# P's low half of a pair's second sequence: from GpSimd to VectorE

### Which function is being tuned?

```python
x = x + xattn(layernorm(x), ctx, ctx, mask)      # 16 sequences of 128 rows, 256 wide; 16 heads of 64
x = x + moe_ffn(layernorm(x))                    # 8 experts, the best 4 of each row

def xattn(qx, kx, vx, mask):
    q, k, v = (heads(t @ W.T + b) for ...)
    scores = where(mask == 0, -2**15 + 1, q @ k.T / sqrt(64))
    alpha = softmax(scores)
    return merge(alpha @ v) @ WO.T + WO_b
def moe_ffn(x):
    weights, ids = top_k(softmax(x @ router_w), 4)
    ...                                          # gelu(x @ up[e]) @ down[e], weighted sum over ids
```

### What does the change do?

The low half of P of the second sequence (b = 1) is subtracted by VectorE, in its program order just ahead of the read-out of V's low half (`proj_read_out(*ahead, 2)`); that of the first sequence stays with GpSimd. The one semaphore `p_split` becomes two, one for each sequence.

```diff
-        p_hi_done, p_split = sem("p_hi_done"), sem("p_split")
+        p_hi_done, p_split = sem("p_hi_done"), [sem(f"p_split{b}") for b in range(2)]
 ...
-                    sp.wait_ge(p_split, 2 * n + b + 1)
+                    sp.wait_ge(p_split[b], n + 1)
 ...
-                    dve.wait_ge(p_split, 2 * (HG * i + g) + b - 1)
+                    dve.wait_ge(p_split[b], HG * i + g)
 ...
+            def probs_low(i, g, b):
+
+                dve.wait_ge(p_hi_done, 2 * (HG * i + g) + b + 1)
+                apart(dve)
+                dve.tensor_tensor(halves[:, b, 1, :, :], probs[:, b, :, :], halves[:, b, 0, :, :],
+                                   ALU.subtract).then_inc(p_split[b], 1)
 ...
                 if "list" in bank_uses(i, g):
                     list_low(i, g, "list")
+                if real(i, g):
+                    probs_low(i, g, 1)
                 if real(i, g + 3):
                     proj_read_out(*ahead, 2)
 ...
                 pool.tensor_tensor(halves[:, b, 1, :, :], probs[:, b, :, :], halves[:, b, 0, :, :],
-                                   ALU.subtract).then_inc(p_split, 1)
+                                   ALU.subtract).then_inc(p_split[b], 1)
 ...
                 if g == HG - 1 and real_pair(i, 1):
                     mask_penalty(i + 1)
-                probs_low(i, g, 1)
                 if g == 1 and real_pair(i, -1):
                     rstd(mv2, ve2, rs2, mv2_done, ve2_done, rs2_done, i - 1)
```

### Where does the old version spend its time?

The page is one execution under the profiler, slowest core; times in us unless marked ns, Lnnn a source line. Parts: engine busy times, 40 slices in busy tenths (PEclk is TensorE's granted clock), DMA queues, the critical chain, the costliest instruction groups (busy, mean ns, idle before and its releaser), DMA issues.

```text
span 754.6 us, 21639 instructions
## 1 busy us (share of the span) xinstructions
PE 667.7 (88%) x6861; PEld 575.4 (76%) x6862; DVE 433.3 (57%) x1345; ACT 440.0 (58%) x1141; POOL 409.7 (54%) x423
## 2 busy tenths in 40 slices
PE   4798988888888878757999999999999999999995
PEld 3587767777767767546888888888888888888774
DVE  4767788787969696863567654443443233323322
ACT  4677978686868777563575455555543334334332
POOL 3135458778787969591554445445544554444432
PEclk9899999999999999897999999999999999999998
DMA  8433838464555535254785565466434543444331
GB/s 278 148 86 64 181 81 172 89 157 100 132 125 125 130 93 119 43 127 80 173 141 119 121 140 85 107 133 140 67 59 84 83 65 61 83 76 45 64 57 22
DMA packets 145304, 80.22 MB, mean 106 GB/s; under 512 B 117760, under 2 KB 140032, under 8 KB 143072
## 3 DMA queue, kind: packets, MB, share of 16 engines
q1 hardware_dynamic: 130464, 52.47, 32.5%
q0 software_dynamic: 13632, 18.62, 15.4%
q10 hardware_dynamic: 1152, 8.39, 3.0%
HBM read 37.77 MB, written 13.50 MB: 68 GB/s over the span
## 4 chain that ended last, share of the span: by engine, by line
PE 54%; DVE 11%; POOL 10%; issue 9%; ACT 7%; DMA 5%; SPq 1%; DVEq 0%; POOLq 0%; ACTq 0%
PE bank L548 18%; PE bank L550 17%; PE bank L549 17%; POOL e_w L397 5%; POOL probs_area L1717 3%; ACT probs_area L925 3%; DMA x2t<-x2h 2%; ACT probs_area L935 1%; DVE probs_area L1133 1%; DVE tied L1224 1%; DMA e_w<-probs_area 1%; DVE xn L1173 1%; ACT v_hi L961 1%; DVE place L1256 1%; SPq L467 1%
## 5 line engine op out<-in xcount | busy, mean ns | idle before, releaser
L548 PE MATMUL bank<-moving,e_w 128*128 128x256 f16 (+1 forms) x880 | 234.2, 268 | 21.7 <-issue 6.4
L550 PE MATMUL bank<-moving,e_w 128*128 128x256 f16 (+1 forms) x880 | 234.4, 268 | 0.0
L549 PE MATMUL bank<-moving,e_w 128*128 128x256 f16 (+1 forms) x880 | 233.6, 268 | 0.0
L1486 DVE TENSOR_TENSOR pt_even<-probs_area 128x512 f16<-128x512 f32 (+1 forms) x156 | 100.4, 644 | 216.8 <-ACT probs_area L1065 216.8
L1812 POOL DMA_INDIRECT out<-y_rows,place_id x71 | 114.8, 1617 | 184.1 <-DVE y_rows L1495 163.5
L1064 ACT ACTIVATE probs_area<-bank 128x512 f16<-128x512 f32 (+1 forms) x156 | 87.2, 559 | 212.7 <-PE bank L550 212.7
L549 PE MATMUL bank<-e_w,probs_area 128*128 x568 | 155.1, 273 | 0.0
L548 PE MATMUL bank<-e_w,probs_area 128*128 x568 | 155.0, 273 | 0.0
L550 PE MATMUL bank<-e_w,pt_even 128*128 x568 | 154.8, 273 | 0.0
L925 ACT ACTIVATE probs_area<-probs_area,low 128x128 f32<-128x128 f32 x256 | 99.2, 389 | 44.8 <-DVE low L1133 44.7
L548 PEld LDWEIGHTS bank<-moving,e_w 128*128 (+1 forms) x880 | 86.4, 98 | 40.4 <-issue 21.0
(11 more groups left out here) (222 smaller groups left out, 1248.7 us busy)
## 6 DMA issues: line engine op xcount, KB each, us to landing
stage<-in_expert_w SPq DMA_DIRECT2D x8, 1024.0 KB, 6.9
stage<-in_expert_w ACTq DMA_DIRECT2D x8, 1024.0 KB, 6.4
e_w<-in_attn_w SPq DMA_DIRECT2D x3, 768.0 KB, 8.1
rows_in<-in_x SPq DMA_DIRECT2D x8, 256.0 KB, 2.9
rows_in<-in_ctx_t SPq DMA_DIRECT2D x8, 256.0 KB, 3.6
x_res<-in_x SPq DMA_DIRECT2D x8, 256.0 KB, 2.9
out<-x SPq DMA_DIRECT2D x8, 256.0 KB, 2.4
normed<-x2h SPq DMA_DIRECT2D x8, 256.0 KB, 2.4
```

Source lines behind the costliest of these rows:

```text
L548: pe.matmul(dst, left_hi, right_hi, start=first, stop=False, skip_group_check=check)
L549: pe.matmul(dst, left_hi, right_lo, start=False, stop=False, skip_group_check=check)
L550: return pe.matmul(dst, left_lo, right_hi, start=False, stop=last, skip_group_check=check)
L1486: dve.tensor_tensor(act_lo[:, q, :, 0:width], act_f[:, q % 2, :, 0:width], act_hi[:, q, :, 0:width], ALU.subtract).then_inc(act_ready, 1)
```

### How long did it take before?

| | before |
|---|---|
| time, median of 3 | 758.4 us (756.13 to 758.95) |
| profiled execution: time, span | 756.48 us, 754.6 us |
| busy share of the span: PE, DVE, ACT, POOL | 88%, 57%, 58%, 54% |
| in 180 to 220 us of the span, busy us of 40: PE, DVE, ACT, POOL | 33.46, 32.76, 29.99, 31.44 |
| in 340 to 755 us, busy us of 415: PE, DVE, ACT, POOL | 393.09, 174.79, 193.21, 187.90 |

### Faster or slower?

The edit saved 1.0% of the run time.

| | before | after |
|---|---|---|
| time, median | 757.26 us (755.85 to 758.95, 4 runs) | 749.8 us (745.55 to 750.15, 4 runs) |
| ratio, 95% interval | | 0.9895 (0.987 to 0.992) |
| profiled execution: time, span | 756.48 us, 754.6 us | 749.62 us, 747.9 us |
| busy us of the span: PE, DVE, ACT, POOL | 667.7, 433.3, 440.0, 409.7 | 667.4, 445.2, 440.1, 383.0 |

A forecast was written before the change was run, and what follows sets the result against it. An engine-changing chain, along GpSimd in steps 1 and 2, was taken to bound each pair of about 40 us. Some 3 us gained over five pairs, less about 1.5 us given back, led to 757.0 us, called close to no change (752.5 to 763.0).

The forecast's parts named there:

- VectorE's subtraction costs 0.69 us and is hidden in step 3: Attention stage, step 3: VectorE idled 0.91 us ahead of V's low half, so its new 0.69 us subtraction is hidden.
- 0.7 us shows in step 1: VectorE, step 1: V's low half came without an idle, so 0.7 us shows and delays the next step's masking.
- 0.7 us shows in step 0: VectorE, step 0: V's low half came without an idle, so 0.7 us shows and delays the next step's masking.
- The turn of step 2 ends 0.7 us earlier a pair: Chain to step 2's turn: GpSimd ended at 213.8 us before; VectorE's path would end at 213.1 us, 0.7 us earlier.
- TensorE can take back at most 0.8 us at a time: TensorE at the turn of step 2: it can regain at most what it waited there, 0.8 us at a time.
- Pairs that build lists on GpSimd gain 0.7 us, the others give back 1.5 us together: Five pairs building lists on GpSimd gain some 3 us together; the others, with GpSimd off the chain, lose about 1.5 us.
- The strongest way to a slower time, VectorE's routing run, 767 us: VectorE's routing through steps 3 and 0 sets pair length; 1.4 us for 6 pairs unrepaid; slower by over 0.5%: chance 0.26.

### Why was the prediction wrong?

The main cause: the change made the kernel 7.5 us faster (757.26 to 749.8 us, ratio 0.9895, interval 0.987 to 0.992) because 32 subtractions left GpSimd, an engine whose reading operations hold up VectorE's and whose list was on the chain. Two runs put one of these back each. With a subtraction of the same size back on GpSimd in step 0 alone, VectorE still doing the real one, the kernel took 754.32 us beside 756.52 us for the kernel before: 2.2 us of gain were left. With GpSimd's time refilled in all steps by zero fills, it took 754.33 us: again 2.2 us. Each takes back some 5 us, of which about 1 us can be TensorE's granted clock (0.974 and 0.973 in these two runs, 0.980 with the whole change; 0.01 of clock went with about 1.7 us among the executions of one kernel, an estimate). The two overlap, since a later GpSimd list also changes which of its operations VectorE meets, so how the 7.5 us divide between them is not settled.

Point by point:

- *VectorE's subtraction costs 0.69 us and is hidden in step 3.* Right: 0.68 or 0.69 us where nothing collided, and in step 3 it ended at 216.93 us, ahead of V's read-out at 217.03 us.
- *0.7 us shows in step 1.* Right: in pair 4, from the read-out of V in step 0 to that in step 1 went from 7.56 to 8.20 us.
- *0.7 us shows in step 0.* This is the step that failed. The stretch from step 3 to step 0 did not grow by 0.7 us; it went from 14.75 to 14.67 us. Before, two routing operations on 16 elements took 1.05 and 1.00 us there, because each stood until GpSimd's current operation was over; after, they took 0.17 us each. In 100 to 340 us of the span the two took 11.6 us before and 3.0 us after. Over pairs 0 to 6 the stretch from step 3 to step 0 went from 99.2 to 95.4 us together, where 0.7 us a pair would have added 4.9 us. The new subtraction paid part of it, as it met another operation of GpSimd (1.60 us instead of 0.69 us). The prediction took the durations of VectorE's rows as fixed and asked only whether there was idle time.
- *The turn of step 2 ends 0.7 us earlier a pair.* Near: counted from the read-out of V in step 0, the turn of x2 landed after 22.05 us before and 21.58 us after, 0.5 us earlier. The way from step 2 to step 3 shortened by 2.30 us (10.00 to 7.70), nearly what left the chain, but that from step 1 to step 2 grew by 1.19 us (7.40 to 8.59), more than the sum allowed. There ScalarE waited 0.75 us for the turn of step 1's P, which took 6.73 us to land (3.1 us is the median of these turns), and which now starts 2.1 us after the 1 MB load of expert weights on the same queue (4.3 us after it before); that the load slows it was not tried by itself. With the 0.7 us of step 0 gone, the pair still came out 0.55 us shorter: two errors that cancelled.
- *TensorE can take back at most 0.8 us at a time.* Too low, since it was read from the wait for turned x2 alone. The waits for turned P, 9.1 us in the attention stage and up to 2.0 us each, were the larger, and fell to 2.6 us.
- *Pairs that build lists on GpSimd gain 0.7 us, the others give back 1.5 us together.* The second is wrong in sign. Only pairs 0 and 1 build no lists; pairs 2 to 7 do, six and not five (GpSimd's first selector is at 116.89 us, in pair 2). From V's read-out in step 0 to that of the next pair, pair 0 shortened from 38.55 to 37.56 us and pair 1 from 39.25 to 37.82 us. GpSimd held VectorE up in pair 0 too: before, VectorE waited 0.55 us there for a value that GpSimd computes behind its subtraction in step 3; after, it didn't wait. The pairs with lists gained 0.6 us (pairs 3 and 4) to 1.8 us: pair 2 went from 39.95 to 38.79 us, pair 5 from 39.71 to 37.90 us and pair 6 from 38.44 to 36.60 us. In pair 5, whose last stretch runs into step 0 of pair 6, the new subtraction met nothing (0.69 us) and the small operations still fell to 0.17 us.
- *The strongest way to a slower time, VectorE's routing run, 767 us.* It did not come, for the reason of step 0: that run held the collisions with GpSimd.

By the start of pair 7 the profiled execution was 8.0 us ahead. At the end it was 6.7 us ahead: TensorE's first expert tile then waited 4.3 us for its gathered rows, 2.3 us before.

Moving one step at a time gave 0.77% for step 1, 0.33% for step 2 and 0.38% for steps 0 and 3. The trace of step 1 alone accounts for 0.3 us in each middle pair, less than a time of 750.82 us beside 755.48 us asks for; where the rest came from stays open, and step 0 was not tried without step 3.

### What carries over to other kernels?

When work moves between VectorE and GpSimd, look at the durations, not only at the idle time: compare each operation with the shortest one of its kind, and see whether a long one ends where an operation of the other engine ends. Taking a reading operation off GpSimd can pay back on VectorE what it costs there; here VectorE took 32 subtractions for 12 us of busy time instead of about 22 us (32 times 0.69 us). The engine that gives the work away can pay as well: GpSimd gave up 37 us of subtractions, and its busy time fell by 27 us. Moving a GpSimd subtraction ahead of four selectors, only within GpSimd's own order, gained 1.8 us at one place of a pair and lost 1.5 us to new collisions at the next (757.31 us beside 755.48 us), so follow a change once round the loop before summing it.

### What did the runs show of the hardware?

- A VectorE operation on 16 elements took 0.17 us, and 1.00 to 1.05 us while a GpSimd subtraction of 512 columns ran: it stood until that ended. A routing operation of 0.29 us took up to 2.15 us behind a GpSimd operation of 2.13 us.
- A GpSimd operation on 2 elements took 0.22 us, and 0.48 us beside a VectorE subtraction of 512 columns.
- Zero fills of GpSimd (0.88 us for two) over the same stretch did not lengthen a VectorE operation with two SBUF inputs (0.28 us).
- A transposing DMA that mostly landed in 3.1 us took 6.4 to 6.7 us in four pairs in which it was issued 2.1 us after a 1 MB load, and at most 4.7 us in the kernel before, where it was issued 3.3 us or more after one. That the load was the reason was not tried by itself.
